# Finishing the last attention block tile by tile, normalising from PSUM, and routing from logits in an attention and mixture-of-experts kernel

**Profiler page.** The page is one execution under the profiler, slowest core; times in us unless marked ns, Lnnn a source line. Parts: engine busy times, 40 slices in busy tenths (PEclk is TensorE's granted clock), DMA queues, the critical chain, the costliest instruction groups (busy, mean ns, idle before and its releaser), DMA issues.

```text
span 1084.7 us, 20164 instructions
## 1 busy us (share of the span) xinstructions
PE 1059.7 (98%) x7425; PEld 712.6 (66%) x7425; DVE 750.6 (69%) x1148; ACT 428.3 (39%) x520; POOL 86.0 (8%) x73
## 2 busy tenths in 40 slices
PE   7999999999999999999999999979999999999997
PEld 4666666666666666666666666667666666666665
DVE  6999588578578579569669669678654554553555
ACT  4655434443343443443343443365323222232221
POOL 1223001001001001002002002010000000000000
PEclk9999999999999999999999999998999999999999
DMA  9000000000000000000000000005000000000001
GB/s 320 1 0 0 1 1 0 0 0 0 0 0 0 0 0 0 0 0 0 0 0 0 0 1 1 0 1 194 2 1 20 19 0 19 19 0 19 19 1 40
DMA packets 14454, 18.39 MB, mean 17 GB/s; under 512 B 1312, under 2 KB 13920, under 8 KB 14048
## 3 DMA queue, kind: packets, MB, share of 16 engines
q1 hardware_dynamic: 13808, 18.06, 4.9%
q10 hardware_dynamic: 624, 0.04, 0.0%
HBM read 13.87 MB, written 4.23 MB: 17 GB/s over the span
## 4 chain that ended last, share of the span: by engine, by line
PE 89%; DVE 7%; issue 3%; DMA 0%; ACT 0%; POOL 0%; DVEq 0%
PE sc L411 27%; PE sc L540 15%; PE acc L423 9%; PE acc L425 9%; PE acc L427 9%; PE acc L554 5%; PE acc L557 5%; PE acc L556 5%; PE sc L398 2%; DVE htot L889 1%; DVE pl L836 1%; DVE ph L834 1%; DVE zbuf L826 1%; PE acc L452 1%; PE sc L384 1%
## 5 line engine op out<-in xcount | busy, mean ns | idle before, releaser
L423 PE MATMUL acc<-vmat,ph 128*128 (+1 forms) x1024 | 279.1, 273 | 3.2 <-DVE pl L836 3.2
L425 PE MATMUL acc<-vmat,ph 128*128 (+1 forms) x1024 | 280.0, 273 | 0.0
L427 PE MATMUL acc<-vmat,pl 128*128 (+1 forms) x1024 | 278.2, 272 | 0.0
L633 ACT ACTIVATE zbuf<-zbuf 128x1024 f32<-128x1024 f32 x128 | 135.3, 1057 | 344.0 <-DVE zbuf L826 343.9
L826 DVE TENSOR_TENSOR zbuf<-sc,lw 128x1024 f32<-128x1024 f32 x128 | 156.6, 1223 | 150.9 <-PE sc L411 150.1
L836 DVE TENSOR_TENSOR pl<-ebuf,ph 128x1024 f16<-128x1024 f32 x128 | 178.4, 1393 | 4.4
L721 ACT ACTIVATE ebuf<-sc,b1sel 128x512 f32<-128x512 f32 x128 | 81.0, 684 | 213.6 <-PE sc L540 213.6
L411 PE MATMUL sc<-xtTh,xnTh 128*128 (+1 forms) x512 | 152.2, 379 | 1.3 <-DVE xtTh L818 1.2
L411 PE MATMUL sc<-xtTl,xnTh 128*128 (+1 forms) x512 | 152.3, 379 | 0.0
L411 PE MATMUL sc<-xtTh,xnTl 128*128 (+1 forms) x512 | 152.3, 379 | 0.0
L1125 DVE CAST ph<-ebuf 128x1024 f16<-128x1024 f32 x64 | 44.4, 694 | 148.8 <-PE acc L557 148.7
(11 more groups left out here) (167 smaller groups left out, 1006.1 us busy)
## 6 DMA issues: line engine op xcount, KB each, us to landing
xres<-in_L_attn_x_dram SPq DMA_DIRECT2D x8, 512.0 KB, 6.7
lw<-in_L_ffn_w_dram SPq DMA_DIRECT2D x16, 256.0 KB, 5.8
out_dram<-xres SPq DMA_DIRECT2D x7, 512.0 KB, 2.9
lw<-lflat SPq DMA_DIRECT2D x1, 1792.0 KB, 12.9
lw<-lflat SPq DMA_DIRECT2D x1, 1232.0 KB, 10.0
xn_f<-in_L_ffn_b_dram SPq DMA_DIRECT2D x1, 1024.0 KB, 9.0
lw<-lflat SPq DMA_DIRECT2D x1, 1008.0 KB, 4.8
out_dram<-xres SPq DMA_DIRECT2D x2, 256.0 KB, 2.3
```

What stands on the lines that cost most here:

```text
L423: pe.matmul(acc[:, t, 0:D + 1], ph[:, u, s * IB + t * P:s * IB + (t + 1) * P], vtile(jt, 0, D + 1), start=(start and s == 0), stop=False)
L425: pe.matmul(acc[:, t, 0:D], ph[:, u, s * IB + t * P:s * IB + (t + 1) * P], vtile(jt, VLO, D), start=False, stop=False)
L427: mm = pe.matmul(acc[:, t, 0:D + 1], pl[:, u, s * IB + t * P:s * IB + (t + 1) * P], vtile(jt, 0, D + 1), start=False, stop=(stop and s == 1))
L633: act.activation(zbuf[:, u], zbuf[:, u], ACT.Tanh).then_inc(tanh_ok, 1)
```

**Timings so far.**

| | us |
|---|---|
| median of 3 runs | 1088.29 |
| lowest and highest | 1086.62, 1088.31 |
| span of the profiled execution | 1084.7 |
| TensorE (PE) busy | 1059.7 (98%) |
| VectorE (DVE) busy | 750.6 (69%) |
| ScalarE (ACT) busy | 428.3 (39%) |
| GpSimd (POOL) busy | 86.0 (8%) |

**Reference program.**

```python
# x: (1, 4096, 256); W: (256, 256); 8 experts, hidden 1024, the 2 best are used
def attn(x, W, b):
    weights = einsum('bsd,btd->bst', matmul(x, W) + b, x)
    lw = where(i != j, 1 / (|i - j| + 1e-7), 0)
    weights = exp(tanh(weights * lw)) * (1 - eye)
    weights = weights / (sum(weights, -1) + 1e-7)
    return matmul(weights, x)

def ffn(h, gate_w, w1, b1, w2, b2):
    probs = softmax(h.mean(axis=1) @ gate_w)      # one routing for the whole sequence
    top_w, top_i = top_k(probs, 2); top_w /= top_w.sum()
    return sum(top_w[e] * (gelu(h @ w1[e] + b1[e]) @ w2[e] + b2[e]) for e in top_i)

x = x + layernorm(attn(layernorm(x), W, b))
x = x + layernorm(ffn(layernorm(x), gate_w, w1, b1, w2, b2))
```

**Modification.** In the last attention block the products with the values are written per tile of 128 rows. From pair 26 on, only tiles 0 and 1 are multiplied between the scores; tiles 2 and 3 of pairs 26 to 28 follow the last scores, and then tile 0, 1, 2 take pairs 29 to 31 one tile after the other, two block transposes come, and tile 3 is last. The split halves of pairs 28 to 31 lie in parts of `lw` instead of `ph` and `pl`. Eight matmuls with a negative identity subtract a row's own value and its weight of 1 in PSUM.

The epilogue of that block reads `acc` in PSUM, one tile at a time: raw statistics, GpSimd's power, residual, statistics, power, `h`. It no longer forms the reciprocal of the denominator; the squared denominator times epsilon is added to the variance instead. The copy of `acc` to SBUF, the subtraction of the diagonal and the reduction of `h` over the four tiles are gone; the mean is accumulated by matmuls of `hsum` and of each tile of `h`. The mean is passed to the gate product as a broadcast operand. The two experts are picked from the logits, and the softmax comes after the picks. The transposes and copies of `h` are spread out: ScalarE copies blocks 0 to 2, makes the high part of the last block's `h`, does the softmax's exp, copies blocks 3 and 4, then the first weights, and blocks 5 and 6 later; 32 dummy transposes replace 88.

The diff, cut to its core (the removed lines of the epilogue and of the routing are in the kernel above):

```diff
-    PF = 3 * NB + 2
+    PF = 3 * NB - 2 + 2 * TB
+    LATE = NP - 4
...
+        lw16 = lw[:, :].bitcast(F16)
+        def pbuf(jp):
+            if jp < LATE:
+                return ph[:, jp % 2], pl[:, jp % 2]
+            at = 4 * IB * (jp - LATE) + 18 * IB if jp < NP - 1 else 0
+            return lw16[:, at:at + 2 * IB], lw16[:, at + 2 * IB:at + 4 * IB]
+        def htdst(b, part):
+            if b < NB - 3:
+                return sc16[:, b % 2, part, :]
+            if b == NB - 1:
+                return sc16[:, 1, part, :]
+            return acc16[:, (2, 0)[b - (NB - 3)] + part, :]
...
-            rebuild_xn(NB - 1)
-            for u in range(2):
-                for i, ts in enumerate(halves):
-                    part_power(3 * NB - 2 + 2 * u + i, u, ts)
-            pool.wait_ge(hs_ok, NB)
+            for t in range(TB):
+                for u in range(2):
+                    part_power(3 * NB - 2 + 2 * t + u, u, slice(t, t + 1))
+            pool.wait_ge(mk_ok, TB)
+            pool.wait_ge(h_tile, TB)
             finish_x1(NB - 1)
...
-            attention(NB - 1, last=True)
             def h_transposes(b):
                 pe.wait_ge(epi_ok, b + 1)
-                if 2 <= b < NB - 1:
-                    pe.wait_ge(ht_hi, b - 1)
-                    pe.wait_ge(ht_lo, b - 1)
                 for part, src in enumerate((xtTh, xtTl)):
-                    dst = sc16[:, b % 2, part, :] if b < NB - 1 else acc16[:, (3, 0)[part], :]
+                    dst = htdst(b, part)
                     for k in range(KD):
                         for t in range(TB):
                             at = b * BLK + t * D + k * P
                             mm = pe.transpose(dst[:, k * IB + t * P:k * IB + t * P + P],
                                               src[:, at:at + P], ident[:, :])
-                mm.then_inc(ht_ok, 1)
+                mm.then_inc(ht_last if b == NB - 1 else ht_ok, 1)
+            lb = NB - 1
+            def pv_tile(jp, t, stop=False):
+                pe.wait_ge(p_ok, lb * NP + jp + 1)
+                hi, lo = pbuf(jp)
+                for s in range(2):
+                    jt = 2 * jp + s
+                    c = s * IB + t * P
+                    pe.matmul(acc[:, t, 0:D + 1], hi[:, c:c + P], vtile(jt, 0, D + 1), start=False, stop=False)
+                    pe.matmul(acc[:, t, 0:D], hi[:, c:c + P], vtile(jt, VLO, D), start=False, stop=False)
+                    mm = pe.matmul(acc[:, t, 0:D + 1], lo[:, c:c + P], vtile(jt, 0, D + 1),
+                                   start=False, stop=(stop and s == 1))
+                if stop:
+                    mm.then_inc(tile_done, 1)
+            def own_row(t):
+                pe.matmul(acc[:, t, 0:D + 1], negid[:, :], vtile(lb * TB + t, 0, D + 1), start=False, stop=False)
+                pe.matmul(acc[:, t, 0:D], negid[:, :], vtile(lb * TB + t, VLO, D), start=False, stop=False)
+            for u in range(2):
+                scores(lb, 1, u)
+                pv(lb, u, u, start=(u == 0))
+            with pe.Fori(1, LATE // 2 - 1) as h:
+                for u in range(2):
+                    scores(lb, h + 1, u)
+                    pv(lb, 2 * h + u, u)
+            pe.wait_ge(negid_ok, 1)
+            for jp in range(LATE - 2, LATE + 1):
+                scores(lb, (jp + 2) // 2, jp % 2)
+                for t in range(2):
+                    pv_tile(jp, t)
+                own_row(jp - (LATE - 2))
+            scores(lb, NP // 2 - 1, 1)
+            own_row(TB - 1)
+            for jp in range(LATE - 2, LATE + 1):
+                for t in range(2, TB):
+                    pv_tile(jp, t)
+            for t in range(TB - 1):
+                for jp in range(LATE + 1, NP):
+                    pv_tile(jp, t, stop=(jp == NP - 1))
             pe.wait_ge(z_ok, NB * NP)
-            for b in range(NB - 1):
-                h_transposes(b)
+            h_transposes(0)
+            h_transposes(1)
+            for jp in range(LATE + 1, NP):
+                pv_tile(jp, TB - 1, stop=(jp == NP - 1))
+            pe.wait_ge(ht_hi, 1)
+            pe.wait_ge(ht_lo, 1)
+            h_transposes(2)
+            def mean_part(rows, first=False, last=False):
+                for k in range(KD):
+                    mm = pe.matmul(acc[:, 0, k:k + 1], rows[:, k * P:(k + 1) * P], tcol[:, :],
+                                   start=(first and k == 0), stop=last, skip_group_check=True)
+                return mm
             pe.wait_ge(consts, 7)
             pe.wait_ge(small_in, 48)
-            pe.wait_ge(hs_ok, NB)
-            pe.wait_ge(acc_out, NT)
+            pe.wait_ge(hs_ok, NB - 1)
+            for t in range(TB - 1):
+                pe.wait_ge(h_tile, t + 1)
+                if t == 0:
+                    mean_part(hsum, first=True)
+                mean_part(accs[:, t, 0:D])
+            pe.wait_ge(ht_hi, 2)
+            pe.wait_ge(ht_lo, 2)
+            h_transposes(3)
+            pe.wait_ge(h_tile, TB)
+            mean_part(accs[:, TB - 1, 0:D], last=True).then_inc(hmean_ok, 1)
+            pe.wait_ge(meanT_ok, 1)
             for k in range(KD):
-                mm = pe.matmul(acc[:, 0, k:k + 1], hsum[:, k * P:(k + 1) * P], tcol[:, :], start=True, stop=True)
-            mm.then_inc(hmean_ok, 1)
-            pe.wait_ge(meanT_ok, KD)
-            for k in range(KD):
-                mm = pe.matmul(acc[:, 1, 0:E], meanB[:, k, :], gate[:, k, :], start=(k == 0), stop=(k == KD - 1))
+                mm = pe.matmul(acc[:, 1, 0:E], meanT[:, k:k + 1].broadcast_to([P, P]), gate[:, k, :],
+                               start=(k == 0), stop=(k == KD - 1))
             mm.then_inc(logit_ok, 1)
             pe.transpose(acc[:, 2, 0:E * FT], b1rows[:, :], identf[0:E * FT, 0:E * FT]).then_inc(b1t_ok, 1)
-            warm_up(WARM, 3)
+            pe.wait_ge(ht_hi, 3)
+            pe.wait_ge(ht_lo, 3)
+            h_transposes(4)
+            pe.wait_ge(b1c_ok, 1)
+            h_transposes(5)
+            pe.wait_ge(lexp_ok, 1)
+            pe.wait_ge(route_ok, TOP)
+            h_transposes(6)
+            pe.wait_ge(ht_hi, 4)
+            pe.wait_ge(ht_lo, 4)
+            warm_up(WARM // 8 * 2, 1)
             h_transposes(NB - 1)
-            warm_up(WARM // 8 * 3, 1)
+            pe.wait_ge(ht_hi, 5)
+            pe.wait_ge(ht_lo, 5)
+            warm_up(WARM // 8 * 2, 0)
...
                 pe.wait_ge(g_ok, n + 1)
+                if fresh and q == 0:
+                    pe.wait_ge(ht_hi, NB - 1)
+                    pe.wait_ge(ht_lo, NB - 1)
                 if not loaded:
...
-            pe.wait_ge(ht_hi, NB - 1)
-            pe.wait_ge(ht_lo, NB - 1)
-            for q in range(2):
-                up(0, q, q, q, first=True)
-            pe.wait_ge(ht_hi, NB)
-            pe.wait_ge(ht_lo, NB)
+            up(0, 0, 0, 0, first=True)
+            pe.wait_ge(ht_last_hi, 1)
+            pe.wait_ge(ht_last_lo, 1)
+            up(0, 1, 1, 1, first=True)
             ffn(0, first=True)
             with pe.Fori(1, NB - 1) as b:
...
             def copy_hT(b):
                 act.wait_ge(ht_ok, b + 1)
-                act.activation(xnTh[:, b * BLK:(b + 1) * BLK], sc16[:, b % 2, 0, :], ACT.Copy).then_inc(ht_hi, 1)
-                act.activation(xnTl[:, b * BLK:(b + 1) * BLK], sc16[:, b % 2, 1, :], ACT.Copy).then_inc(ht_lo, 1)
-            for b in range(NB - 1):
+                act.activation(xnTh[:, b * BLK:(b + 1) * BLK], htdst(b, 0), ACT.Copy).then_inc(ht_hi, 1)
+                act.activation(xnTl[:, b * BLK:(b + 1) * BLK], htdst(b, 1), ACT.Copy).then_inc(ht_lo, 1)
+            for b in range(3):
                 copy_hT(b)
+            act.wait_ge(h_tile, TB)
+            act.activation(bass.AP(xtTh, (NB - 1) * BLK, [[NB * BLK, P], [D, TB], [1, D]]), accs[:, :, 0:D],
+                           ACT.Copy).then_inc(h_high, 1)
             act.wait_ge(lmax_ok, 1)
             act.activation(rt[:, 0, :], acc[:, 1, 0:E], ACT.Exp, bias=rc[:, 1:2]).then_inc(lexp_ok, 1)
...
+            copy_hT(3)
+            copy_hT(4)
             w1_high(0)
-            act.wait_ge(ht_ok, NB)
-            act.activation(xnTh[:, (NB - 1) * BLK:NB * BLK], acc16[:, 3, :], ACT.Copy).then_inc(ht_hi, 1)
+            act.wait_ge(ht_last, 1)
+            act.activation(xnTh[:, (NB - 1) * BLK:NB * BLK], htdst(NB - 1, 0), ACT.Copy).then_inc(ht_last_hi, 1)
+            w1_high(1)
             w2_high(0)
-            w1_high(1)
-            w2_high(1)
+            copy_hT(5)
             act.wait_ge(b1sel_ok, TOP)
             act.wait_ge(table_ok, 1)
             for q in range(NQ):
                 if q + 2 < NQ:
                     w1_high(q + 2)
                 gelus(q, q % 2, q, fresh=(q < 2))
+                if q == 0:
+                    copy_hT(6)
+                    w2_high(1)
...
+            def late_split(jp):
+                n = (NB - 1) * NP + jp
+                hi, lo = pbuf(jp)
+                ve.wait_ge(exp_ok, n + 1)
```

(141 more changed lines are left out.)

19 lines of the change are left out of this document (removed).

**Forecast.** The prediction took the kernel as TensorE-bound nearly everywhere except the changed seam; a conversion 3.7 us earlier, about 0.5 us clock loss and no later stall were summed to about 3.6 us off 1088.3, giving 1084.7 us, range 1082.2 to 1087.6.

**Effect.** The edit saved 0.58% of the run time.

| | before | after |
|---|---|---|
| median, us | 1087.90 (4 runs) | 1081.11 (4 runs) |
| lowest and highest, us | 1086.62, 1088.31 | 1081.10, 1081.31 |
| profiled execution: span, us | 1084.7 | 1079.3 |
| profiled execution: own time, us | about 1086.5 (span and 1.8) | 1081.1 |

The change makes the kernel faster: ratio 0.9942, 95% interval 0.993 to 0.9954, or 6.8 us of the medians. In each of 18 further runs of the kernel before, the time is its span and 1.8 us, and these runs lie between 1086.55 and 1088.62 us; the profiled span of 1084.7 us therefore belongs to one of the quick executions, and the two profiled spans differ by less (5.4 us) than the medians.

A forecast was written before the change was run, and what follows sets the result against it.

The forecast's parts named there:

- the place: Seam from the last attention product (718.17 us) to the first feed-forward matmul (743.21): 25 us through VectorE epilogue, routing, weight transfer and conversion.
- Reduction and sum, 2.4 us, and broadcast, 1.6 us, gone: Between h and the gate: reduction and sum (728.36 to 730.75, 2.4 us) and the mean's broadcast (1.6 us) go.
- h near 727.5, about 1 us won: Last block's epilogue: four VectorE tiles in a row at 3.4 us each, h done near 727.5 instead of 728.36.
- Index 1.3 us earlier by picking from the logits: Routing: picking from logits cuts about 1.3 us; first expert index near 730.3 instead of 736.6, 6.3 us earlier in all.
- ScalarE would not be ready for the weights: Before the feed-forward part: weights land about 734.7, but ScalarE, after exp and table load, copies blocks 3 and 4 until about 737.3.
- Half clock at the feed-forward part, 0.5 us lost: Feed-forward entry: with 32 dummies for 88, TensorE may start before the clock is back from 1.2 GHz, costing about 0.5 us.
- the earlier conversion of the first weights: Feed-forward start: first conversion on ScalarE at about 737.3 instead of 741.07 us, 3.7 us earlier.

**Why the prediction was right in direction and too small.**

The forecast of 1084.7 us, at least 1082.2, was too high: the change measured 1081.11 us. The direction was right, and so was the place. The main cause of the measured 6.8 us is the stretch between the last attention products and the first feed-forward product. In the profiles, first products start at 743.04 us before and 738.14 after, although the profile after was 0.62 us behind when the changed order of products began: 5.5 us. Two parts of the change carry it. With the order of the last products alone undone the kernel took 1085.58 us instead of 1081.11, and with the reduction over the tiles and the broadcast of the mean alone put back 1084.59. These two losses, 4.5 and 3.5 us, add up to more than the whole, because the epilogue tile by tile costs something itself. With the order alone undone, h ends 2.1 us later than in the kernel before (731.61 against 728.32 us, less the 1.22 us by which that profile was behind at pair 28). VectorE needs 13.5 us from its first instruction on the finished products to the end of h after the change (713.25 to 726.79) and needed 11.0 before (717.37 to 728.32). So the order of the products wins 4.2 us in the traces, and 2.1 of them pay for the longer chain.

Step by step:

- **Reduction and sum, 2.4 us, and broadcast, 1.6 us, gone.** Right in size: from the end of h to the first read of the logits the stretch fell from 6.17 to 2.38 us, 3.8 of the forecast 4.0. But the reason for the 1.6 was only partly the broadcast. Before, a GpSimd subtraction of 2.27 us started at 730.82 and ran beside the two VectorE instructions, which took 1.56 us. With that subtraction moved behind the picks they took 0.48, though the kernel before as a whole did not get measurably faster by it (1087.72 us against 1087.42), since the GpSimd instruction then stood beside a VectorE instruction of the routing. What the change removed there was 0.5 us of work and 1.1 us of contention.
- **h near 727.5, about 1 us won.** This term was mis-sized. I put 3.4 us on a tile, with an exposed GpSimd power of 0.8 us in each; the trace shows powers of 0.54 to 0.65 us and 3.11 us from one tile's residual to the next (718.13, 721.25, 724.36). The end of h at 726.79, less the 0.62 us of lag, is 726.2: 2.15 us won, 1.3 more than summed.
- **Index 1.3 us earlier by picking from the logits.** The index is earlier, but it wasn't on the path. ScalarE waits for the negated maximum, which the change makes only after both picks, then does exp, a table load and four block copies, and only then converts the weights. TensorE's transposes of blocks 5 and 6 wait for the same exp. With the picks made from the probabilities again the index came 1.3 us later, the first product came 1.3 us earlier and the time was 1080.57 us, no slower than 1081.11. The forecast did say that ScalarE would not be ready for the weights; it did not see that the new order made ScalarE later than it needed to be.
- **Half clock at the feed-forward part, 0.5 us lost.** It did not happen. The forecast feared that TensorE would enter the feed-forward part at 1.2 GHz with fewer dummy transposes. The granted clock was 0.50 from 726 to 735 us and 0.92 over 735 to 738, back at 2.4 GHz before the first product. The concern was sound all the same: with the 32 dummies left out TensorE was busy for 0.94 us between 735 and 738, the granted clock fell back to 0.50 over 738 to 740, and the kernel took 1082.23 us. The Trainium skill, in "TensorE: Matmul & The Clock Gate", section "What's actually happening", says that the throttled clock is the default and that activity releases it; the trace of this run agrees, with 0.87 over 735 to 738 and 0.50 behind the wait.
- **88 dummies against 32, not in the sum.** The forecast had the transfer and conversion of the first weights end last before the first product. Before, the dummies themselves ended last: the first weights were split at 742.42 and the first product started at 743.04, right behind the last dummy. After, the split ended at 737.99 and the product started at 738.14, with the dummies done at the same time. That is some 0.5 us that the forecast did not count.
- **GpSimd's rebuild of the last block's rows, 0.6 us, not in the sum at all.** The diff shows it removed, and the forecast gives it no term. A VectorE split beside it took 2.80 us instead of 1.23, and VectorE's work behind it ran late until TensorE waited 0.27 us for a split at 683.03. The lag between the profiles falls by 0.56 us there, and with the rebuild put back the split was 2.80 us again and the time 1081.82 us, which by itself is not clear of the 1081.11. The Trainium skill, in "SBUF — State Buffer", section "Who interferes with whom", says that a VectorE instruction with two SBUF inputs contends with a GpSimd instruction that reads SBUF, and calls the port pair that they share an exclusive lock. The trace agrees: GpSimd ended at 675.90 and the split at 676.98, 1.08 us later, where an undisturbed one takes 1.23.

The forecast's own terms do not give its sum: 3.7 us for the earlier conversion of the first weights, less 0.5 for the clock, is 3.2 and not 3.6. Summed anew: 3.7 forecast for the conversion, 1.3 for the VectorE chain, 0.5 for the dummies, 0.6 for GpSimd and nothing for the clock, 6.1 us. The profiles give 6.5 without the start-up, of which 0.4 lies in the last transfer to memory and is no effect of the change. The medians give 6.8, or 6.5 against the 1087.63 us of the 18 further runs; the rest is not explained and is small beside the 2.1 us over which those runs spread. The error on the index does not show in this sum, since the forecast took the start of the feed-forward part from ScalarE and not from the index.

The range failed because its low end (1082.2 us) allowed for only 2.5 us beyond the sum, while four terms (the chain, the clock, the dummies, GpSimd) were off to the same side, and two of them (GpSimd, the dummies) were readable in the trace of the kernel before.

**What to carry to other kernels.**

Where a chain of small steps follows the last product, finish one tile early and let the other engine's chain hide behind the remaining products; here that order was worth 4.5 us with no product less, though an epilogue tile by tile took 2.1 us of it back. When a diff removes a large GpSimd instruction, look in the trace for a VectorE instruction beside it that is longer than its kind, and price the instruction by its effect on that one; moving it is no gain if it lands beside another. An earlier result counts only if the engine that consumes it is free: follow each engine through its own sequence of instructions to the point of use before booking the time.

**What was unexpected of the hardware.**

GpSimd instructions over 128x1024 elements stretched three kinds of VectorE instruction: a 128x1024 subtraction from 1.23 to 2.80 us, two 128x128 multiplications from 0.48 to 1.56 us together, and an 8-element comparison from 0.23 to 1.86 us, ending 1.08, 0.27 and 0.03 us after GpSimd. GpSimd paid too: the same subtraction took 1.89 us in the changed kernel, and 2.27 and 2.73 us in the two cases where a VectorE cast or subtraction was under way when it started. A VectorE reduction that started at 726.98, beside GpSimd's subtraction (727.09 to 728.98, in the run with the sum put back), took 1.93 us and so kept the length that it has alone (1.93 in the kernel before).

The half clock near the start differs between profiles of nearly the same kernel. The profiled execution of the kernel before shows none there (1.00 over 10 to 18 us). The one with a single wait more on GpSimd shows a short stretch (0.50 over 10 to 12 us), and so do the changed kernel and its variants. At pair 24 the profiles that have one are 0.3 to 1.8 us later than the one without. A profile's span can therefore be off by more than 1 us against another of nearly the same kernel, and differences of that size are to be read from a common point behind the start.
